# Four gate-up units of the dense experts behind the picking product, eight dense experts at the other end of the list

### What does this kernel compute?

```python
x = x + attn_a(layernorm(x))          # 2 x 1024 tokens, 256 features
x = x + ffn(layernorm(x))             # "layer 1" below
x = x + attn_b(layernorm(x))          # sliding window, 32 heads
x = x + ffn(layernorm(x))             # "layer 2" below, same weights

def ffn(x):                           # 32 experts, INTER = 96
    probs = softmax(x @ gate_weight.T)
    topv, topi = top_k(probs, 8)
    # shares under TAU = 0.05 are dropped, the others are scaled to sum to 1
    for e in range(32):
        g, u = split(x @ w_gu[e].T)
        out += (silu(g) * u) @ w_d[e].T * combine[:, e]
```

### Which lines change?

- The dense experts are the first eight instead of the last eight. The mask for the ranks is taken from the other 24 columns, and the shares `cw` are written in two operations, the 24 picked experts first.
- Of the 16 early gate-up units, 7 stand ahead of the ranks and 5 ahead of the list columns. The other 4 (`FrontUnit`) stand behind the picking product. ScalarE applies silu to them behind its scaling of the 12 others, VectorE multiplies and scales in one operation for each expert straight out of PSUM, behind its first four index copies. They use two PSUM banks in turn, so that unit j waits for VectorE's work on unit j - 2.
- The clearing of `seen_q` in layer 1 (one ScalarE operation of 4096 columns ahead of the pipeline) becomes four of 1024 columns, one in each slot of the pipeline's opening.

```diff
-        EARLY_UNITS, BEFORE_RANKS = NT, 8
+        FRONT = 4
+        EARLY_UNITS, BEFORE_RANKS = NT - FRONT, 7
+        class FrontUnit:
+            def __init__(self, j):
+                self.j, self.t, self.ring, self.bank, self.n = j, EARLY_UNITS + j, j % 2, (PDY, PGU[1])[j % 2], EARLY_UNITS + j + 1
...
 # TensorE, behind the picking product
             eng.wait_ge(s_wd, 32)
-            eng.wait_ge(F.dense_pool, EARLY_UNITS + NT)
+            for j in range(FRONT):
+                f = FrontUnit(j)
+                wait_past(eng, F.dense_added, j - 1)
+                for k in range(KC):
+                    ins = eng.matmul(ps[:, f.bank, :], xnT[:, k, f.t * P:(f.t + 1) * P], wgu_sb[:, k, dense_cols(0)],
+                                     start=k == 0, stop=k == KC - 1)
+                ins.then_inc(F.dense_pe, 1)
+            eng.wait_ge(F.dense_pool, 2 * EARLY_UNITS)
...
 # ScalarE
-            for t in range(NT):
+            for t in range(EARLY_UNITS):
                 for lo, hi, e in segments(0):
                     ins = eng.activation(early_h[:, t, lo:hi], early_h[:, t, lo:hi], ACT.Copy, scale=cw[:, t, e:e + 1])
                 ins.then_inc(F.dense_pool, 1)
+            for j in range(FRONT):
+                f = FrontUnit(j)
+                eng.wait_ge(F.dense_pe, f.n)
+                wait_past(eng, F.dense_added, j - 1)
+                eng.activation(dense_s[:, f.ring, :], ps[:, f.bank, 0:DC], ACT.Silu).then_inc(F.dense_act, 1)
...
-            beside_tiles = {0: (dense_silu(1), dense_copy_h(0)), 1: (dense_silu(2), dense_copy_h(1)), 2: (dense_copy_h(2),)}
+            def clear(c):
+                def run(d):
+                    if F.n == 0 and isinstance(d.g, int) and d.g == 0:
+                        eng.activation(seen_q[:, 2 * c:2 * c + 2, :, :].rearrange("p g h n -> p (g h) n"),
+                                       zeros[:, 0:P].unsqueeze(1).broadcast_to([P, HEADS // 4, P]), ACT.Copy).then_inc(s_clear, 1)
+                return run
+            beside_tiles = {0: (dense_silu(1), dense_copy_h(0), clear(0)), 1: (dense_silu(2), dense_copy_h(1), clear(1)),
+                            2: (dense_copy_h(2), clear(2)), 3: (clear(3),)}
             steps = loaded(eng, F)
-            if F.n == 0:
-                eng.wait_ge(F.made, F.PICKED)
-                eng.activation(seen_q[:, :, :, :].rearrange("p g h n -> p (g h) n"),
-                               zeros[:, 0:P].unsqueeze(1).broadcast_to([P, HEADS, P]), ACT.Copy).then_inc(s_clear, 1)
...
 # VectorE
-            eng.tensor_tensor(all_(act_bf), left[:, :, 0:ES], prob[:, :, 0:ES], ALU.not_equal).then_inc(F.told, 1)
+            eng.tensor_tensor(all_(act_bf), left[:, :, ND:], prob[:, :, ND:], ALU.not_equal).then_inc(F.told, 1)
...
-            eng.tensor_tensor(all_(cw), all_(val), token_cols(col["rsum"]), ALU.mult).then_inc(F.told, 1)
+            by_token = lambda n: col["rsum"][:, :].unsqueeze(2).broadcast_to([P, NT, n])
+            d.add(eng.tensor_tensor(cw[:, :, 0:ES], val[:, :, ND:], by_token(ES), ALU.mult))
+            eng.wait_ge(F.dve, d.now)
+            eng.tensor_tensor(cw[:, :, ES:], val[:, :, 0:ND], by_token(ND), ALU.mult).then_inc(F.told, 1)
...
 # VectorE, behind the first four index copies
+            for j in range(FRONT):
+                f = FrontUnit(j)
+                eng.wait_ge(F.dense_act, f.n)
+                for lo, hi, e in segments(0):
+                    ins = eng.scalar_tensor_tensor(out=early_h[:, f.t, lo:hi], in0=dense_s[:, f.ring, lo:hi], scalar=cw[:, f.t, e:e + 1],
+                                                   in1=ps[:, f.bank, DC + lo:DC + hi], op0=ALU.mult, op1=ALU.mult)
+                ins.then_inc(F.dense_added, 1)
...
 # the weights as laid out ahead of the launch
-    dense = gu[:, ES:].reshape(D, ND, 2, INTER)...
+    dense = gu[:, :ND].reshape(D, ND, 2, INTER)...
-    wd = down[:, :ES]
+    wd = down[:, ND:]
```

More of the change, by code:

```diff
@@ L541, in pe @@
             def pe(self, n):
-                return EARLY_UNITS + 6 * self.g + n
+                return NT + 6 * self.g + n
             def act(self, n):
-                return EARLY_UNITS + 5 * self.g + n
+                return NT + 5 * self.g + n
             def dve(self, n):
-                return 3 * self.g + n
+                return FRONT + 3 * self.g + n
         class BehindTile:
@@ L559, in pe @@
             def pe(self, n):
-                return EARLY_UNITS + 6 * (NT - BEHIND) + self.nth(n)
+                return NT + 6 * (NT - BEHIND) + self.nth(n)
             def act(self, n):
-                return EARLY_UNITS + 5 * (NT - BEHIND) + self.nth(n)
+                return NT + 5 * (NT - BEHIND) + self.nth(n)
             def dve(self, n):
-                return 3 * (NT - BEHIND) + self.nth(n)
+                return FRONT + 3 * (NT - BEHIND) + self.nth(n)
         def behind(beside_tiles):
@@ L1066, in experts_sum @@
             eng.tensor_tensor(flat, flat, incoming[:, i * U * D:(i + 1) * U * D], ALU.add).then_inc(F.dense_added, 1)
-            eng.wait_ge(F.dense_added, 3 * NT + i + 1)
+            eng.wait_ge(F.dense_added, FRONT + 3 * NT + i + 1)
             xs = flat.rearrange("p (k t c) -> p k t c", k=KC, c=D)
@@ L1115, in experts_gpsimd @@
                 eng.wait_ge(F.scat[u], steps * 16 + 16)
-            eng.wait_ge(F.dense_pe, EARLY_UNITS + 6 * NT)
+            eng.wait_ge(F.dense_pe, NT + 6 * NT)
         def experts_sync(eng, F):
@@ L1420, in window_tensor @@
             eng.wait_ge(V.ln.xt, NT)
-            eng.wait_ge(s_clear, 1)
+            eng.wait_ge(s_clear, 4)
             for j in range(PAIRS - LAG):
@@ L1753, in lay_out @@
     gu = f("ffn_gate_up_proj").transpose(2, 0, 1)
-    dense = gu[:, ES:].reshape(D, ND, 2, INTER).transpose(0, 2, 1, 3).reshape(D, 2, ND * INTER // DC, DC)
+    dense = gu[:, :ND].reshape(D, ND, 2, INTER).transpose(0, 2, 1, 3).reshape(D, 2, ND * INTER // DC, DC)
     dense = dense.transpose(0, 2, 1, 3).reshape(D, ND * GU)
-    wgu = np.concatenate([gu[:, :ES].reshape(D, ES * GU), dense], 1).reshape(KC, P, E * GU).transpose(1, 0, 2)
+    wgu = np.concatenate([gu[:, ND:].reshape(D, ES * GU), dense], 1).reshape(KC, P, E * GU).transpose(1, 0, 2)
     down = f("ffn_down_proj").transpose(2, 0, 1)
-    wd = down[:, :ES]
-    wdd = down[:, ES:].transpose(1, 0, 2).reshape(ND * INTER // P, P, D).transpose(1, 0, 2)
+    wd = down[:, ND:]
+    wdd = down[:, :ND].transpose(1, 0, 2).reshape(ND * INTER // P, P, D).transpose(1, 0, 2)
     arrays = dict(x=f("attn_a_x").reshape(T, D), wa=wa, wb=wb, gate=gate, wgu=wgu, wd=wd, wdd=wdd,
```

### What did one profiled run look like?

How to read it: one execution, slowest core, us unless ns; L and a number is a source line. 1 busy time by engine, 2 the same in 40 slices (tenths; PEclk the granted TensorE clock), 3 DMA queues, 4 the chain that set the end, 5 groups by cost and what they waited for, 6 DMA issues and landing times.

```text
span 1141.3 us, 24286 instructions
## 1 busy us (share of the span) xinstructions
PE 972.2 (85%) x6632; PEld 733.8 (64%) x6633; DVE 666.3 (58%) x2646; ACT 520.7 (46%) x1333; POOL 623.7 (55%) x716
## 2 busy tenths in 40 slices
PE   4879859999997737999999999998777599999963
PEld 3657437777775436777777777776734377777742
DVE  4365753434433287888888888885457444433434
ACT  2223373333333245677667766766224633333320
POOL 1011215877788644666666666665121267877871
PEclk9986879999999968999999999999578899999997
DMA  8951003555555540000000000000520045555557
GB/s 329 320 205 37 10 22 61 88 89 83 88 87 87 71 143 1 1 3 1 2 2 2 2 2 2 2 2 1 212 93 0 27 75 88 88 89 84 89 77 235
DMA packets 56910, 82.81 MB, mean 73 GB/s; under 512 B 9488, under 2 KB 51728, under 8 KB 56208
## 3 DMA queue, kind: packets, MB, share of 16 engines
q0 software_dynamic: 25344, 36.78, 19.7%
q1 hardware_dynamic: 30752, 43.14, 11.1%
q10 hardware_dynamic: 720, 1.65, 0.4%
HBM read 48.37 MB, written 33.18 MB: 71 GB/s over the span
## 4 chain that ended last, share of the span: by engine, by line
PE 34%; DVE 13%; issue 7%; DMA 5%; POOL 2%; SPq 1%; ACT 0%; DVEq 0%; POOLq 0%; ACTq 0%
DVE ps L1574 4%; PE ps L1399 4%; PE ps L708 3%; PE ps L1369 3%; PE ps L1384 3%; DMA acc<-yo,sidx 3%; PE ps L651 3%; PE ps L756 3%; PE ps L732 3%; PE ps L1328 2%; PE ps L774 2%; DMA wgu_sb<-wgu 2%; DVE top L1574 2%; PE ps L1332 1%; PE ps L1343 1%
## 5 line engine op out<-in xcount | busy, mean ns | idle before, releaser
L1102 POOL DMA_INDIRECT acc<-yo,sidx x132 | 209.1, 1584 | 46.2 <-issue 35.7
L1574 DVE CUSTOM_DVE_ANT_0 ps<-ps,cst 128x256 f32<-128x256 f32 x512 | 206.0, 451 | 48.4 <-PE ps L1369 46.8
L1665 POOL TENSOR_SCALAR_AFFINE_SELECT expd<-expd 128x512 f32<-128x512 f32 x256 | 157.8, 634 | 105.2 <-ACT expd L1517 100.5
L1092 POOL DMA_INDIRECT xg<-table,gidx x132 | 130.0, 985 | 127.3 <-DVE gidx L1015 66.9
L1517 ACT ACTIVATE expd<-ps 128x512 f32<-128x512 f32 x256 | 147.9, 602 | 75.7 <-PE ps L1384 74.7
L708 PE MATMUL ps<-wgu_sb,xnT 128*128 128x512 f32 x256 | 122.7, 605 | 0.0
L1036 DVE SCALAR_TENSOR_TENSOR dense_h<-dense_s,cw,ps 128x96 f32<-128x96 f32 (+2 forms) x224 | 50.7, 286 | 119.5 <-ACT dense_s L816 119.5
L756 PE MATMUL ps<-wgu_sb,xgT 128*128 x528 | 110.5, 332 | 1.4 <-DVE hh L1022 1.1
L1022 DVE SCALAR_TENSOR_TENSOR hh<-sg,xg,ps 128x96 f32<-128x96 f32 x132 | 41.5, 314 | 111.1 <-ACT sg L842 95.9
L732 PE MATMUL ps<-wd_sb,dense_hT 128*128 128x256 f32 x384 | 98.3, 380 | 1.8 <-ACT dense_hT L822 1.8
L816 ACT ACTIVATE dense_s<-ps 128x256 f32<-128x256 f32 x64 | 24.5, 383 | 152.0 <-PE ps L708 152.0
(11 more groups left out here) (225 smaller groups left out, 2055.1 us busy)
## 6 DMA issues: line engine op xcount, KB each, us to landing
wgu_sb<-wgu SPq DMA_DIRECT2D x2, 6144.0 KB, 17.9
acc<-zeros SPq DMA_DIRECT2D x4, 2176.0 KB, 27.2
expd<-acc SPq DMA_DIRECT2D x8, 512.0 KB, 6.6
xnT<-acc SPq DMA_DIRECT2D x16, 256.0 KB, 6.7
wd_sb<-wd SPq DMA_DIRECT2D x1, 2304.0 KB, 28.7
xg<-table,gidx POOLq DMA_INDIRECT x132, 2.9
acc<-yo,sidx POOLq DMA_INDIRECT x132, 3.8
x_res<-x SPq DMA_DIRECT2D x4, 512.0 KB, 10.6
```

What stands on the lines that cost most here:

```text
L1092: eng.indirect_dma_start(out=xg[:, b.u, :], out_offset=None, in_=table, in_offset=bass.IndirectOffsetOnAxis(ap=gidx[:, b.u:b.u + 1], axis=0))\
L1102: eng.indirect_dma_start(out=F.accs[b.u % NACC], out_offset=bass.IndirectOffsetOnAxis(ap=sidx[:, b.u:b.u + 1], axis=0), in_=yo[:, b.u, :], ...
L1574: eng.tensor_tensor_reduce(out=scores, in0=scores, in1=cc(f"mask{at.slot}"), scale=1.0, scalar=-BIG, op0=ALU.add, op1=ALU.max, accum_out=t ...
L1665: eng.affine_select(out=e, in_=e, compare_op=ALU.is_ge, fill=0.0, base=0, pattern=[[0, 4], [-sign, P]], channel_multiplier=sign).then_inc( ...
```

### How fast was the old version?

| what | before |
|---|---|
| median of three runs | 1143.03 us |
| the profiled execution's own time | 1143.14 us |
| its span in the profile | 1141.3 us |
| TensorE busy | 972.2 us (85%) |
| VectorE busy | 666.3 us (58%) |
| GpSimd busy | 623.7 us (55%) |
| ScalarE busy | 520.7 us (46%) |
| mean granted TensorE clock | 0.934 of full speed |

### What was expected?

The prediction took list building, a VectorE and TensorE chain nothing else hides, as what the change acts on. 5 - 0.3 + 7 = about 12 us less made 1131; it predicted 1130 us, range 1113 to 1134 us.

### What happened to the run time?

Faster: a run takes 3.5% less time than it did.

The changed kernel took 1102.83 us, the median of four runs (1102.10 to 1103.91), against 1143.22 us (1142.13 to 1144.16) for the kernel before: a ratio of 0.965 with a 95% interval of 0.9636 to 0.9664, 40.4 us less. The forecast was 1130 us with a range of 1113 to 1134 us.

A forecast was written before the change was run, and what follows sets the result against it.

The forecast's parts named there:

- sum of 1131 us: Whole kernel: 5 us from layer 1 lists, minus 0.3, plus 7 from layer 2, about 12 us less.
- unchanged number of steps: Both pipelines: the other gathered experts most likely leave the step count as it was, giving 1130 us.
- one step less in one layer: Pipeline: rounding of the other experts' blocks may drop a step of 12.7 us, which would make 1118 us.
- the strongest way to slower: Both pipelines get a step more: 1131 + 25.4 = 1156 us; slower by over 0.2% had chance 0.04.
- The rest of the sum: List building in both layers: 5 - 0.3 + 7 = about 12 us gained, step count unchanged.
- the units in the hole: TensorE's 8.46 us idle before its first turn takes four units, 7 us of work; first block's fourth 0.5 to 1.5 us late.
- The list columns in layer 1: Layer 1 list building: with five units ahead, columns come at about 125.5 instead of 130.6, 5 us back.
- The ranks: Layer 1 list building: the ranks gain nothing, since VectorE is busy until then.
- The second share operation: VectorE in list building: splitting the share operation costs some 0.3 us.
- The lists of layer 2: One unit less ahead of the ranks gives 1.75 us, three less behind 5.2 us: 7 us.
- The return: Pipeline opening: a warmer TensorE clock and the clearing gone from the front give back about the 0.5 to 1.5 us lateness.
- The clearing, forecast to give part of the return: Front of the pipeline: with the warmer clock, its removal from there gives back about the 0.5 to 1.5 us lateness.

### Why was the prediction wrong: two steps fell away, one in each layer?

**The main cause** is two pipeline steps less, one in each layer. The forecast's sum of 1131 us held the number of blocks fixed. With the other experts gathered, layer 1 filled 64 block slots instead of 68, and layer 2 60 instead of 64. With the exchange of the experts alone the kernel took 1117.62 us against 1143.67 us, 26.1 us less, about two thirds of the 40.4 us. With an empty step put back into each layer of the changed kernel it took 1129.87 us, 27.0 us more.

**The step that failed** is the forecast's view that an unchanged number of steps was likeliest, and with it the range. It priced a step rightly from the pace of GpSimd, 3.18 us a block and 12.7 us a step. When a step was added, the pipelines grew by 12.57 and 12.67 us; when one was taken away, they shrank by 12.6 and 11.8 us. It also named one step less in one layer (1118 us), and a step more in both layers as the strongest way to slower, but never a step less in both, which would have been 1131 - 25.4 = 1106 us, below its low end of 1113 us. The profile's page of the kernel before gave 132 gathers, 33 groups of four, and said nothing of how full the last group of a layer was. The routing of the reference for these inputs, counted by expert and rounded up to blocks of 128, gives it: 66 and 63 blocks before, 63 and 58 after, which whole steps turn into 68 and 64, then 64 and 60. That count is arithmetic on the inputs, and it alone would have moved the forecast to 1106 us.

**The rest of the sum, about 12 us for the moved units.** The units and the split clearing alone, without the exchange of the experts, took 1130.51 us, 13.2 us less than the kernel before. That is close to the 12 us, but two misses offset each other in it: the lists brought 11.0 us where 12 were forecast, and the units in the hole, forecast as even, brought 2.45 us.

**The list columns in layer 1, forecast 5 us.** Right: from the first top 8 to the columns 30.28 us became 25.40 us. VectorE's wait for the columns fell from 5.79 to 0.89 us. The ranks gained 0.2 us, next to nothing, as said, because VectorE was still busy when they were ready. The second share operation, priced at 0.3 us, took 0.29 us, while the first became 0.13 us shorter.

**The lists of layer 2, forecast 7 us.** Right in its waits: three units less behind the ranks took 4.9 us off in every execution. One unit less ahead of them took 2.2 us off in the changed kernel, but 1.3 us with the units alone and 1.8 us with the empty steps added, around the 1.75 us of the forecast. A sixth unit moved away from behind the ranks would bring next to nothing. In layer 2 VectorE had the input of the columns ready at 838.43 + 0.99 = 839.42 us and TensorE began their product at 839.47 us, so that the 0.88 us still waited is the product itself; in layer 1 TensorE already waits 1.92 us for VectorE. What is left there is the 7.34 us that VectorE waits for the ranks. The units ahead of them start only when the weights have landed, after TensorE has been idle for 7.46 us; no run moved that load.

**The units in the hole, forecast as even.** The forecast had the third unit wait until ScalarE's scaling, a silu and VectorE were through, and the first block come 0.5 to 1.5 us late. In layer 1 TensorE did stop, for 1.52 us, and the first turn of a block came 0.2 us later after the picking product. In layer 2 it came 0.8 us later for another reason: the four units ran without a stop, but at a mean granted clock of 0.80. The return was larger than forecast. In the kernel before, TensorE had been idle for 8.46 us before it turned (transposed) the first gathered block, and it did the opening of layer 1 at a mean granted clock of 0.60, that is, for most of it at 1.2 GHz. After the change it had last worked on the moved units and did the opening at 1.00, 2.4 GHz, and the first dense gate-up unit there took 1.88 us instead of 3.62. With the idle time filled by matmuls whose results nobody reads, and nothing else changed, the kernel before took 1139.33 us, 4.3 us less (3.1 to 5.9). The Trainium skill, page "TensorE: Matmul & The Clock Gate", section "What's actually happening", says that "the default state is throttled, and activity releases the throttle"; the trace agrees, with 0.60 behind the idle time and 1.00 behind the four units.

**The clearing, forecast to give part of the return.** Each of the four pieces takes 1.06 us, inside the opening of the pipeline, where one operation of 3.60 us had stood in front of it. The first stretch of that opening, to the second dense gate-up unit, became 2.5 us shorter with the moved units and the split clearing, and only 1.6 us with the filled idle time, where the clearing stayed whole. The pipeline of layer 1 as a whole gained 1.7 us in both. So these executions, one of each, put nothing of the return down to the split of the clearing. That the pieces hold back ScalarE's copies and take back what the first stretch gains is argued from the order of the work, not shown by a run.

### What carries over to other kernels?

Where a loop's length follows from the data and is rounded up, a change of what goes into it is first a change of its count: work that count out from the inputs before pricing anything else. Look for where TensorE's independent work makes another engine wait, as the early units did here, and for a hole in which TensorE itself waits for something else. Moving the work into the hole shortened the wait, and here the matmuls behind the hole also ran at the higher clock. Price a step by the pace of the engine that sets it; in this kernel a step of padding rows cost as much as a full one.

### What did the runs show of the hardware?

- A gather and a scatter whose rows are all padding cost GpSimd as much as full ones. With eight empty blocks added, the scatters stayed at 1549/1587/1629 and 1549/1587/1633 ns (shortest, median, longest) and the gathers at a median of 987 ns, and the two steps cost 12.57 and 12.67 us.
- Matmuls whose results nobody reads made a kernel faster. 16 more in each layer, 8.83 us of work placed where TensorE had been idle, took 4.3 us off (3.1 to 5.9), although in layer 2 the first turn of a block came 0.7 us later than before. The granted clock behind them was 1.00, where it had been 0.60 and 0.71 behind the idle time.
